# Second query tile of the attention scores as three rounded products, with queries made three units ahead

## The chip, the cores and the metric

The kernel runs on one core of a Trainium2 chip. The metric is the device time of one execution in microseconds (us); lower is better.

## The reference, cut to what matters

One transformer layer with modulation, over x of 16 batches x 256 tokens x 256 features, all in float32. First attention with low-rank projections and 16 heads, then a feed-forward part with a router.

```python
q = rmsnorm(h @ wq_a.T, q_norm_w) @ wq_b.T            # 16 heads of 128 + 64
kv_c, k_pe = split(h @ wkv_a.T)                       # 64 latent + 64 rotary, shared by all heads
q_pe, k_pe = apply_rope(q_pe), apply_rope(k_pe)
k_nope, v = split(rmsnorm(kv_c, kv_norm_w) @ wkv_b.T)
scores = einsum("bqhd,bkhd->bhqk", [q_nope, q_pe], [k_nope, k_pe]) * SCALE
probs = softmax(where(causal, scores, min))           # 256 x 256, causal
x = x + ga * (einsum("bhqk,bkhd->bqhd", probs, v) @ wo.T)
x = x + gb * (h2 + sigmoid(router) * (gelu(h2 @ w1 + b1) @ w2 + b2))
```

## The kernel before

The weights are folded first, so that a head's query meets the 64 latent and the 64 rotary numbers of a key directly: a score is one product over 128 rows. The kernel has three stages. The first normalises x and makes the low-rank query (qn_t), the key (key_t) and the latent (lat) of every batch. The second is the attention, and the third the feed-forward part, one batch after the other.

The attention works on units. A unit u = 8 b + p is a pair of heads p of batch b; there are 8 units to a batch and 128 in all. Every engine has a function attention(b) with a loop over the eight p, in an order written out by hand, and a hardware loop runs it for batches 1 to 14. Batches 0 and 15 are written out, with first and last set. The engines meet in semaphores alone. In each slot p:

- TensorE does scores of unit u (L589), turn_probs of unit u - 2 (transposes, L600), queries of unit u + 2 (ten passes of 256 columns, L568 to L575), and by p one of weigh (probabilities by latents, L617) and project (L448 to L450). The function three makes a product of two float32 operands out of three passes of their rounded high and low parts (hi hi, lo hi, hi lo). The queries and the projection work on such parts already. scores is one full float32 product per query tile: the first tile of 128 queries against 128 keys, the second against all 256.
- VectorE adds the mask and takes the row minimum (masked, L916 and L918), makes the reciprocals of the sums (invert, L944), copies the transposed probabilities of the even head (keep_pt, L937), and does the first part of the rotation of unit u + 2 (rotate, L928 and L929). split_q (L900, L904), split_o (L948) and gate (L956) come once or a few times in a batch.
- ScalarE copies the latent rows of unit u + 1 (latent_rows, L1305 and L1306), copies the other head's transposes (keep_pt, L1326) and takes the exponentials with their sums (exps, L1316). round_q (L1282, L1286), round_o (L1341), swap_key (L1296) and keep_latent come once or a few times in a batch.
- GpSimd finishes the rotation of unit u + 1 (finish_rope, three instructions, L1544 to L1549), scales the probabilities of unit u - 1 (normalise, L1559), and once a batch adds the gated result to x (add_out, L1587).
- SP loads one row of gates a batch. After the attention it loads for the feed-forward part.

queries writes bank 0, and may do so again when latent_rows has read it. scores writes banks 1 and 2, when masked has read them. The query tile has two buffers (p % 2).

## Time and profile before

| | |
|---|---|
| median of 3 runs | 882.59 us (882.51 to 882.74) |
| the profiled execution, its own time | 883.48 us |
| its span | 881.7 us |
| TensorE matmul, busy | 858.1 us, 97% |
| GpSimd, busy | 690.7 us, 78% |
| VectorE, busy | 630.6 us, 72% |
| ScalarE, busy | 621.0 us, 70% |

The span is what the profile shows from the first to the last instruction; the execution's own time has 1.8 us more around it. In the rows below PE is TensorE, PEld its weight load, DVE VectorE, ACT ScalarE, POOL GpSimd. An x8 or x32 behind a line of PE counts passes: a float32 matmul is recorded as two of them. All times are us unless marked ns.

### The profile page before, as it was taken

The page shows a single profiled execution, that of the slowest core. Times are in us where ns is not written, and L with a number is a line of the kernel's source. Part 1 is how long each engine was busy: PE and PEld are TensorE (multiplying, and loading weights), DVE is VectorE, ACT ScalarE, POOL GpSimd, SP SyncE. Part 2 cuts the span into 40 slices and gives each one's busy share as a digit, 9 for nine tenths or more (in the row PEclk, how much of TensorE's full clock was granted, in tenths as well). Part 3 has the DMA queues.
Part 4 walks back from the last instruction along what each step waited for, and adds up shares of the span by engine and source line. Part 5 has one row for each costly group of instructions (what it writes and reads, how often), then busy time and mean ns, then how long its engine had stood idle before and what let it go on. Part 6 is the DMA issues. An engine that isn't in the chain of part 4 may idle for free.

```text
span 881.7 us, 23982 instructions
## 1 busy us (share of the span) xinstructions
PE 858.1 (97%) x6856; PEld 782.6 (89%) x6856; DVE 630.6 (72%) x2704; ACT 621.0 (70%) x2109; POOL 690.7 (78%) x890
## 2 busy tenths in 40 slices
PE   6999999999999999999999999999998999999997
PEld 4677789999899998999989999899987999999997
DVE  6887667676676766767667676676767787777875
ACT  3687778777777777777777777777766655566553
POOL 2888888888988889888898888988887276767663
PEclk9999999999999999999999999999999999999999
DMA  9801000000000000000000000000003012211111
GB/s 316 253 2 45 1 3 8 0 6 0 6 6 0 6 0 6 6 0 6 0 6 6 0 6 0 6 6 0 6 1 115 13 60 59 59 55 46 49 46 42
DMA packets 20159, 27.63 MB, mean 31 GB/s; under 512 B 2240, under 2 KB 16320, under 8 KB 19616
## 3 DMA queue, kind: packets, MB, share of 16 engines
q1 hardware_dynamic: 19040, 26.81, 9.6%
q10 hardware_dynamic: 1056, 0.41, 0.2%
q0 software_dynamic: 32, 0.03, 0.1%
q8 instruction: 14, 0.23, 0.1%
q14 instruction: 17, 0.14, 0.1%
HBM read 22.99 MB, written 4.26 MB: 31 GB/s over the span
## 4 chain that ended last, share of the span: by engine, by line
PE 88%; POOL 4%; DVE 4%; issue 1%; ACT 1%; ACTq 0%; POOLq 0%; DVEq 0%
PE bank L589 18%; PE bank L617 10%; PE bank L448 10%; PE bank L449 10%; PE bank L450 10%; PE bank L600 9%; PE bank L568 3%; PE bank L574 3%; PE bank L569 3%; PE bank L575 3%; PE bank L570 3%; PE bank L486 2%; POOL probs L1559 1%; PE bank L670 1%; POOL rms_r L1500 1%
## 5 line engine op out<-in xcount | busy, mean ns | idle before, releaser
L1559 POOL TENSOR_TENSOR probs<-probs,row_inv 128x256 f32<-128x256 f32 (+1 forms) x256 | 210.1, 842 | 30.2 <-DVE row_inv L944 22.3
L1316 ACT ACTIVATE probs<-scored,row_min 128x128 f32<-128x128 f32 (+1 forms) x512 | 226.1, 445 | 1.2
L1326 ACT ACTIVATE pt<-bank 128x384 f32<-128x384 f32 x128 | 63.1, 493 | 117.9 <-PE bank L600 117.9
L916 DVE CUSTOM_DVE_ANT_0 scored<-bank,mask_pad 128x128 f32<-128x128 f32 x256 | 73.4, 287 | 99.4 <-issue 88.8
L1547 POOL TENSOR_TENSOR query<-pe_rot,pe_cos 64x256 f32<-64x256 f32 x128 | 92.9, 726 | 31.9 <-ACT query L1306 26.6
L589 PE MATMUL bank<-key_t,query 128*128 (+2 forms) x512 | 108.6, 335 | 1.7 <-POOL query L1549 1.6
L918 DVE CUSTOM_DVE_ANT_0 scored<-bank,mask_pad 128x256 f32<-128x256 f32 x256 | 107.4, 420 | 0.0
L600 PE MATMUL bank<-ident,probs 128*128 128x128 f32 x768 | 105.7, 274 | 1.5 <-DVE pt L937 1.0
L600 PEld LDWEIGHTS bank<-ident,probs 128*128 128x128 f32 x768 | 90.2, 141 | 17.8 <-POOL probs L1559 5.9
L589 PE MATMUL bank<-key_sw,query 128*128 (+2 forms) x512 | 104.7, 327 | 0.0
L1549 POOL TENSOR_TENSOR query<-pe_rot,pe_cos 64x256 f32<-64x256 f32 x128 | 94.1, 735 | 10.1
L1544 POOL TENSOR_TENSOR pe_rot<-pe_rot,rope 128x256 f32<-128x256 f32 x128 | 94.1, 735 | 9.8 <-DVE pe_rot L929 7.2
L1316 ACT ACTIVATION_READ_ACCUMULATOR probs<-scored,row_min 128x1 f32 x512 | 96.8, 189 | 0.0
L617 PE MATMUL bank<-pt,lat_now 128*64 128x256 f32 (+1 forms) x1024 | 90.3, 329 | 0.0
L928 DVE TENSOR_TENSOR pe_cos<-bank,rope 128x256 f32<-128x256 f32 x128 | 54.4, 425 | 48.8 <-PE bank L575 34.5
L568 PE MATMUL bank<-q_hi,wq_hi 128*128 128x256 f32 x256 | 83.1, 324 | 1.7 <-ACT query L1306 1.7
L617 PEld LDWEIGHTS bank<-pt,lat_now 128*64 128x64 f32 x1024 | 64.1, 137 | 22.8
L589 PEld LDWEIGHTS bank<-key_sw,query 128*128 128x128 f32 x512 | 77.3, 191 | 6.6
L1048 DVE TENSOR_TENSOR act_lo<-act_full,act_hi 128x512 fp32r<-128x512 f32 x64 | 60.4, 946 | 22.0 <-ACT act_full L1440 21.6
L448 PE MATMUL bank<-wq_hl,act_hi 128*128 128x256 f32 x256 | 73.6, 288 | 2.6 <-DVE act_lo L1048 2.5
L589 PEld LDWEIGHTS bank<-key_t,query 128*128 128x128 f32 x512 | 67.5, 190 | 8.5 <-issue 5.3
L448 PE MATMUL bank<-wout_hi,o_hi 128*128 128x256 f32 x256 | 72.6, 284 | 1.6 <-DVE o_lo L948 1.6
(168 smaller groups left out, 2692.3 us busy)
## 6 DMA issues: line engine op xcount, KB each, us to landing
mod_h<-mod_rows SPq DMA_DIRECT2D x16, 256.0 KB, 3.5
out_x<-f_out SPq DMA_DIRECT2D x15, 256.0 KB, 2.2
x_sb<-in_L_attn_hidden_states SPq DMA_DIRECT2D x3, 1024.0 KB, 15.5
mod_g<-mod_rows SPq DMA_DIRECT2D x16, 128.0 KB, 2.9
gate_a<-mod_rows SPq DMA_DIRECT2D x16, 128.0 KB, 2.9
qn_t<-in_L_ffn_w SPq DMA_DIRECT2D x2, 1024.0 KB, 7.6
wqn_nat<-in_wqn_rows SPq DMA_DIRECT2D x1, 1536.0 KB, 14.5
wmod_late<-in_L_wmod SPq DMA_DIRECT2D x1, 1024.0 KB, 12.5
```

The source lines that it names most:

```text
L448: mm(out_ap, lh, rh, start=start, stop=False, **kw)
L449: mm(out_ap, ll, rh, start=False, stop=False, **kw)
L568: mm(dst[tile], wq_hi0[:, w[tile]], q_hi0[:, :], start=(tile == 0), stop=False, skip_group_check=True)
L589: last = mm(bank[1 + j][:, q0:q0 + n], query[:, p % 2, j * S + q0:j * S + q0 + P], key, start=(q0 == 0), stop=True, skip_group_check=True)
L600: last = nc.tensor.transpose(bank[3 + j][:, n * P:n * P + P], probs[:, p % 2, j, n * P:n * P + P], ident[:, :])
L617: last = mm(bank[5 + i // 2][64 * j:64 * j + 64, (i % 2) * S + S - n:(i % 2) * S + S], lat_now[:, k * KL:k * KL + KL], pt[:, i, j, c0:c0 + ...
L918: v.tensor_tensor_reduce(out=o[:, P:SCORE], in0=s[:, P:SCORE], in1=mask_pad[:, :], scale=-SCALE, scalar=3.0e38, op0=ALU.add, op1=ALU.min, ...
L1316: last = a(probs[:, p % 2, j, c], scored[:, p % 2, j, c], ACT.Exp, scale=-1.0, bias=row_min[:, p % 2, n:n + 1], accum_out=row_sum[:, p % 2 ...
L1544: g.tensor_tensor(pe_rot[:, p % 2, :], pe_rot[:, p % 2, :], rope[:, S:2 * S], ALU.mult).then_inc(pool_step, 1)
L1547: g.tensor_tensor(query[0:64, p % 2, S:2 * S], pe_rot[0:64, p % 2, :], pe_cos[0:64, p % 2, :], ALU.add).then_inc(pool_step, 1)
L1549: g.tensor_tensor(query[64:128, p % 2, 0:S], pe_rot[64:128, p % 2, :], pe_cos[64:128, p % 2, :], ALU.add).then_inc(a_query, 1)
L1559: last = g.tensor_tensor(part, part, inv[:, :, t:t + 1].broadcast_to([P, 2, n]), ALU.mult)
```

## The change

The scores of the second query tile are made of three rounded products instead of one full one. ScalarE rounds the second tile of a unit's queries (round_late) and VectorE subtracts to get the rest (split_late), each one instruction of 128x256 a unit. The keys of a batch are rounded and split in halves too (round_key on ScalarE in p = 1, split_key on VectorE in p = 3 and 4, each twice a batch), into tiles key_hi and key_lo with two buffers that share room with act_full. The first query tile stays a full product. TensorE does near_scores, then turn_probs, then far_scores, then weigh, and the queries after it, now for unit u + 3. The query tile gets four buffers; the fourth shares room with mod_g, so SP loads mod_g after the last scores. VectorE's slot has a new order: keep_pt first, masked in two parts with split_o between, then split_late of unit u + 1, the rotation of unit u + 3, and the reciprocal of the unit itself, not of the one before. On ScalarE the slot begins with round_late of unit u + 1, and latent_rows is for unit u + 2. keep_pt and round_o stand before or after latent_rows, by p. GpSimd normalises first and then finishes the rotation of unit u + 2. Before the attention stage there are one more block of queries, its rotation and latent rows, and the first roundings and splits.

```diff
@@ sync
             for slot in range(2):
                 load_h(slot, slot)
-                load_g(slot, slot)
...
+            sp.wait_ge(a_score, 2 * NP * B)
+            for slot in range(2):
+                load_g(slot, slot)
@@ tensor
-            def scores(b, p, first=False):
+            def near_scores(b, p, first=False):
                 u = NP * b + p
                 pe.wait_ge(a_query, u + 1)
+                pe.wait_ge(a_latq, u + 1)
...
-                    for q0, n in ((0, P), (P, S)):
-                        key = (key_t[:, bass.ds(b * S, n)], key_sw[:, bass.ds((b % 2) * S, n)])[j]
-                        last = mm(bank[1 + j][:, q0:q0 + n], query[:, p % 2, j * S + q0:j * S + q0 + P], key,
-                                  start=(q0 == 0), stop=True, skip_group_check=True)
+                    key = (key_t[:, bass.ds(b * S, P)], key_sw[:, bass.ds((b % 2) * S, P)])[j]
+                    mm(bank[1 + j][:, 0:P], query[p % 4][:, j * S:j * S + P], key, start=True, stop=True, skip_group_check=True)
+
+            def far_scores(b, p):
+                u = NP * b + p
+                pe.wait_ge(a_late, u + 1)
+                if p == 0:
+                    pe.wait_ge(k_split, 2 * (b + 1))
+                for j in range(2):
+                    cols = bass.ds((b % 2) * 2 * S + j * S, S)
+                    last = three(bank[1 + j][:, P:SCORE], (late_hi[:, p % 2, j, :], late_lo[:, p % 2, j, :]),
+                                 (key_hi[:, cols], key_lo[:, cols]), False, True, skip_group_check=True)
                     last.then_inc(a_score, 1)
@@ tensor, attention
-                    scores(b, p, first and p == 0)
+                    near_scores(b, p, first and p == 0)
...
                         turn_probs(*before(b, p, 2))
-                    if p + 2 < NP:
-                        queries(b, p + 2)
-                    elif not last:
-                        queries(b + 1, p + 2 - NP)
+                    far_scores(b, p)
                     if p % 4 == 1 and (not first or p >= 5):
                         weigh(*group(b, p, 5))
+                    if p + 3 < NP:
+                        queries(b, p + 3)
+                    elif not last:
+                        queries(b + 1, p + 3 - NP)
@@ vector
+            def split_key(b, half):
+                dve.wait_ge(k_hi_done, 2 * b + half + 1)
...
+                v.tensor_tensor(key_lo[:, cols], src, key_hi[:, cols].bitcast(F32), ALU.subtract).then_inc(k_split, 1)
+
+            def split_late(b, p):
+                u = NP * b + p
+                dve.wait_ge(a_late_hi, u + 1)
+                src = query[p % 4].rearrange("p (j n) -> p j n", j=2)[:, :, P:S]
+                v.tensor_tensor(late_lo[:, p % 2, :, :], src, late_hi[:, p % 2, :, :].bitcast(F32), ALU.subtract).then_inc(a_late, 1)
@@ vector, attention (the whole slot after the change, but for the last batch's own work)
+                    if p == 5 and not last:
+                        split_q(b + 1, 0)
+                    if not first or p >= 2:
+                        keep_pt(*before(b, p, 2))
...
+                    masked(b, p, 0)
                     if p % 4 in (2, 3) and (not first or p >= 6):
                         split_o(*group(b, p, 4 + p % 4), p % 4 - 2)
...
+                    masked(b, p, 1)
+                    if p + 1 < NP:
+                        split_late(b, p + 1)
...
+                    if p % 4 == 1:
+                        if p == 5 and not last:
+                            split_q(b + 1, 1)
+                        invert(b, p)
+                    if p + 3 < NP:
+                        rotate(b, p + 3)
...
+                    if p in (4, 5) and not first:
+                        gate(b - 1, p - 4)
+                    if p in (3, 4) and not last:
+                        split_key(b + 1, p - 3)
+                    if p % 4 != 1:
+                        invert(b, p)
@@ scalar
+            def round_late(b, p):
+                u = NP * b + p
+                act.wait_ge(a_query, u + 1)
+                act.wait_ge(a_latq, u + 1)
+                if not isinstance(b, int) or u >= 2:
+                    act.wait_ge(a_score, 2 * (u - 1))
+                src = query[p % 4].rearrange("p (j n) -> p j n", j=2)[:, :, P:S]
+                a(late_hi[:, p % 2, :, :], src, ACT.Copy).then_inc(a_late_hi, 1)
@@ gpsimd, finish_rope
-                pool.wait_ge(a_latq, u + 1)
+                if not isinstance(b, int) or u >= 4:
+                    pool.wait_ge(a_score, 2 * (u - 3))
@@ gpsimd, attention
-                    if p + 1 < NP:
-                        finish_rope(b, p + 1)
...
                     if not first or p >= 1:
                         normalise(b, p - 1) if p else normalise(b - 1, NP - 1)
+                    if p + 2 < NP:
+                        finish_rope(b, p + 2)
```

## Rows read from the trace of the kernel before

**Rows 1.** Busy time by stretch: PE, PEld, DVE, ACT, POOL (instructions), PEclk, DMA share, GB/s.

```profile
70.00:150.00 80.00, 76.27 (x564) 65.54 (x563) 54.69 (x268) 61.42 (x230) 67.47 (x102) 1.00 0.05 15
...
300.00:400.00 100.00, 100.00 (x823) 91.86 (x823) 68.20 (x351) 76.19 (x269) 86.27 (x112) 1.00 0.01 3
...
640.00:680.00 40.00, 35.93 (x289) 31.50 (x289) 29.18 (x133) 25.95 (x91) 34.63 (x45) 1.00 0.19 63
```

**Rows 2.** Chain of waits, 300 to 345 us: start, duration (us), what.

```profile
301.29 1.31 PE bank L589 x8
302.60 0.66 PE bank L600 x6
303.25 0.12 PE bank L568
...
305.15 1.31 PE bank L589 x8
...
312.23 2.75 PE bank L617 x32
...
338.16 1.31 PE bank L589 x8
```

**Rows 3.** Waits, 225 to 600 us: total us, times, longest us.

```profile
ACT pt L1326 <- PE bank L600: 72.2, 82, 1.3
...
POOL query L1547 <- ACT query L1306: 17.3, 40, 0.7
```

**Rows 4.** Timeline of VectorE in one unit (p = 7): start, duration (us), instruction.

```profile
301.99 0.28 DVE L916 CUSTOM_DVE_ANT_0 scored<-bank,mask_pad 128x128 f32<-128x128 f32 x1 [1.19 <-issue]
...
303.29 0.66 DVE L948 TENSOR_TENSOR o_lo<-bank,o_hi 128x512 fp32r<-128x512 f32 x1
...
303.87 0.55 DVE L937 COPY pt<-bank 128x384 f32<-128x384 f32 x1
...
304.48 0.42 DVE L928 TENSOR_TENSOR pe_cos<-bank,rope 128x256 f32<-128x256 f32 x1
...
304.82 0.45 DVE L929 STREAM_SHUFFLE pe_rot<-bank 128x256 f32<-128x256 f32 x1
```

**Rows 5.** Timeline of ScalarE in the same unit.

```profile
303.29 0.50 ACT L1326 ACTIVATE pt<-bank 128x384 f32<-128x384 f32 x1 [0.98 <-PE bank L600]
...
303.68 0.39 ACT L1316 ACTIVATE probs<-scored,row_min 128x128 f32<-128x128 f32 x1
...
305.43 0.36 ACT L1305 ACTIVATE query<-bank 64x256 f32<-64x256 f32 x1
```

**Rows 6.** Timeline of GpSimd in the same unit.

```profile
300.53 1.27 POOL L1587 TENSOR_TENSOR x_sb<-x_sb,gated 128x512 f32 x1
301.96 0.73 POOL L1544 TENSOR_TENSOR pe_rot<-pe_rot,rope 128x256 f32<-128x256 f32 x1 [0.17 <-POOL x_sb L1587]
...
304.40 1.61 POOL L1559 TENSOR_TENSOR probs<-probs,row_inv 128x256 f32<-128x256 f32 x2
305.97 0.73 POOL L1544 TENSOR_TENSOR pe_rot<-pe_rot,rope 128x256 f32<-128x256 f32 x1
```

**Rows 7.** Subtractions of two SBUF operands on VectorE, and GpSimd beside them.

```profile
L900 DVE TENSOR_TENSOR q_lo<-qn_t,q_hi 128x256 fp32r<-128x256 f32 x10 | 4.1, 411 | 0.0
...
L904 DVE TENSOR_TENSOR q_lo<-qn_t,q_hi 64x128 fp32r<-64x128 f32 x2 | 0.6, 286 | 0.0
...
258.75 1.09 DVE L904 TENSOR_TENSOR q_lo<-qn_t,q_hi 64x128 fp32r<-64x128 f32 x2 [0.69 <-ACT q_hi L1286]
...
257.14 1.82 POOL L1559 TENSOR_TENSOR probs<-probs,row_inv 128x256 f32<-128x256 f32 x2
258.92 0.77 POOL L1544 TENSOR_TENSOR pe_rot<-pe_rot,rope 128x256 f32<-128x256 f32 x1
```

**Rows 8.** Groups by line, ScalarE, 225 to 600 us: busy us, mean ns, idle before.

```profile
L1282 ACT ACTIVATE q_hi<-qn_t 128x256 fp32r x10 | 4.2, 417 | 0.0
```

**Rows 9.** Timeline of GpSimd after the attention stage.

```profile
692.25 1.01 POOL L1564 TENSOR_TENSOR f_rstd<-f_var,half_neg 128x2 f32<-128x2 f32 x1 [10.21 <-DVE f_var L1015]
```

More of the change, by code:

```diff
@@ L177, in adaln_layer @@
         pt = sb("pt", [P, 4, 2, SCORE], F32, a_ctx)
-        query = sb("query", [P, 2, 2 * S], F32, a_ctx)
+        query_n = sb("query_n", [P, 3, 2 * S], F32, a_ctx)
+        query = [query_n[:, n, :] for n in range(3)] + [query_3[:, :]]
         pe_cos = sb("pe_cos", [P, 2, S], F32, a_ctx)
@@ L708, in _ @@
             turn_k(B - 2)
+            queries(0, 2)
             attention(0, first=True)
@@ L992, in attention @@
                         low_w(1)
-                    if p == 4 and not first:
-                        gate(b - 1, 0)
-                    if p == 5 and not last:
-                        split_q(b + 1, 0)
-                        split_q(b + 1, 1)
             def chain(b, n, ins):
@@ L1091, in _ @@
             rotate(0, 1)
+            for half in range(2):
+                split_key(0, half)
+            split_late(0, 0)
+            rotate(0, 2)
             base = step[0]
@@ L1351, in attention @@
                     if p + 1 < NP:
-                        latent_rows(b, p + 1)
+                        round_late(b, p + 1)
                     elif not last:
-                        latent_rows(b + 1, 0)
-                    if p % 4 in (2, 3) and (not first or p >= 6):
+                        round_late(b + 1, 0)
+                    if (not first or p >= 2) and p % 4 == 1:
+                        keep_pt(*before(b, p, 2))
+                    if p % 4 == 2 and (not first or p >= 6):
+                        round_o(*group(b, p, 4 + p % 4), p % 4 - 2)
+                    if p + 2 < NP:
+                        latent_rows(b, p + 2)
+                    elif not last:
+                        latent_rows(b + 1, p + 2 - NP)
+                    if (not first or p >= 2) and p % 4 == 0:
+                        keep_pt(*before(b, p, 2))
+                    if p % 4 == 3 and (not first or p >= 7):
                         round_o(*group(b, p, 4 + p % 4), p % 4 - 2)
@@ L1358, in attention @@
                         keep_latent(b)
-                    if not first or p >= 2:
+                    if (not first or p >= 2) and p % 4 in (2, 3):
                         keep_pt(*before(b, p, 2))
@@ L1363, in attention @@
                     exps(b, p, 0)
-                    if p in (0, 4) and not last:
-                        swap_key(b + 1, p // 4)
-                    if p == 5 and not last:
+                    if p in (0, 1) and not last:
+                        swap_key(b + 1, p)
+                    if p == 4 and not last:
                         round_q(b + 1, 0)
+                    exps(b, p, 1)
+                    if p == 4 and not last:
                         round_q(b + 1, 1)
-                    exps(b, p, 1)
+                    if p == 1 and not last:
+                        for half in range(2):
+                            round_key(b + 1, half)
                     if last and p >= NP - 2:
@@ L1410, in _ @@
                     swap_key(0, b - 7)
+                if b == B - 2:
+                    for half in range(2):
+                        round_key(0, half)
+            round_late(0, 0)
             keep_q(B - 2)
             keep_latent(0)
+            latent_rows(0, 1)
             attention(0, first=True)
@@ L1629, in _ @@
                     limited_gates((4, 5, 6, 8, 9, 10, 11).index(b))
+            finish_rope(0, 1)
             attention(0, first=True)
```

78 lines of the change are left out of this document (49 added, 29 removed).

## The prediction, made before the changed kernel ran

> **What bounds the kernel now.** I read the busy time by stage first. In the attention stage TensorE is busy for the whole of 300 to 400 us, with the clock at 1.00, while GpSimd is busy for 86.3, ScalarE for 76.2 and VectorE for 68.2 of the 100 us [rows 1]. Then the chain of waits. Between 300 and 345 us it is made of TensorE alone, one matmul line after the other without a hole, and a batch of eight units lasts 338.16 - 301.29 = 36.87 us [rows 2]. Third, the waits of the same stage: the other engines wait for TensorE (ScalarE 72.2 us for the transposes) or for each other, and no wait of TensorE's matmuls is large enough to be listed [rows 3]. So in this stage time taken from TensorE comes off the end, until another engine is out of slack. The two ends of the stage differ: TensorE is busy for 76.3 of 80 us at the start and 35.9 of 40 us at the end [rows 1].
>
> **What TensorE saves.** A unit's scores are 8 passes in 1.31 us for four instructions, of 128, 256, 128 and 256 columns. Six passes of the transposes, 128 columns each, take 0.66, so 0.11 each [rows 2]. The first-tile scores are four such passes, 0.44; the second-tile scores are the other 1.31 - 0.44 = 0.87. In their place come six rounded passes of 256 columns. From the first pass of the queries at 303.25 to the next scores at 305.15 there are sixteen of that kind (ten of the queries, six of the projection): 1.90 / 16 = 0.119 each [rows 2]. Six make 0.71. The saving is 0.16 (0.156 unrounded) a unit, 1.25 a batch, 20.0 over 128 units. A batch of TensorE work becomes 36.87 - 1.25 = 35.62. The bounds of this term: the new passes load a new weight each time, as the sixteen do, so I see no reason for more; if each took 0.145 the saving would be gone.
>
> **What the other engines get.** Eight late roundings and two key roundings a batch go to ScalarE. The nearest row is the rounding of 128x256 from SBUF, 0.417 [rows 8]; 10 x 0.42 = 4.2. Its busy share now is 28.1 of 36.87 a batch, so 32.3 of 35.6. VectorE gets ten subtractions of 128x256 with both inputs in SBUF. The same shape, once a batch in this stage (q_lo's first part), takes 0.411 [rows 7], 4.1 a batch, on top of 25.1. Its bound from above: the pair of half-size subtractions takes 0.286 each in the first 90 us, but 1.09 for both at 258.75 while GpSimd works, so 0.25 is added to each [rows 7]; with 0.66 for each new one it is 6.6, total 31.7 of 35.6 (below: 29.2). GpSimd gets nothing new. Its cycle in a unit is 305.97 - 301.96 = 4.01, and the addition to x takes 1.43 once a batch (300.53 to 301.96) [rows 6]: 8 x 4.01 + 1.43 = 33.5. It loses its short wait for the latent rows (17.3 us in 375, [rows 3]), because that wait goes to TensorE and ScalarE, where the rows are there a unit earlier.
>
> GpSimd does pay for VectorE's two-input work. Its normalisation takes 1.61 (304.40) and 1.82 at 257.14, where the 128x256 subtraction ran beside it [rows 6, 7]: 0.21 lost. From below, its product beside the smaller pair took 0.77 at 258.92 and takes 0.73 at 301.96 [rows 6, 7]: 0.04 lost. Ten more subtractions cost it 0.4 to 2.1 a batch, and a batch comes to 33.9 to 35.6 beside TensorE's 35.62. I take 0.15 each: 35.0. TensorE still bounds, by very little. The Trainium skill's page "SBUF — State Buffer", section "Who interferes with whom", says that a VectorE instruction with two SBUF inputs contends with a GpSimd one that reads SBUF, and that whichever starts second is held until the first is done. By that rule the trace agrees in kind, and its full length is the rival below that ends slower.
>
> **Where the order bites.** The changed slots of TensorE are 0.156 shorter: 3.71 without a weighing, where now 305.15 - 301.29 = 3.86 is spent. VectorE's slot: masks with the reciprocal 303.29 - 301.99 = 1.30, the o_lo split 0.58, the pt copy 0.61, the rotation 0.34 + 0.45 [rows 4], then the late split. In p = 3 that is 1.30 + 0.58 + 0.61 + 0.79 + 0.41, and 0.41 for a key split: 4.10 (4.60 with contention). In p = 4 it is 3.86 (4.36), with the gate at 0.34 in place of the o_lo split. Both are over 3.71, so VectorE enters p = 5 late. I follow it: far scores of the first head are done 1.5 after the slot of p = 3 begins; masks, split, late split, rotation, key split and reciprocal end at about 5.0, 1.25 into p = 4; by the sum above it is 1.4 late in p = 5, then q_lo first part 0.41, pt 0.61, masks 1.21, late split 0.41, q_lo second part 1.09: done 5.1 after the slot's start. TensorE wants it for the low-order queries of the next batch after first-tile scores, transposes and second-tile scores (0.44 + 0.66 + 0.71 = 1.81), the weighing's 2.75 [rows 2] and six query passes, 0.71: 5.3. No wait without contention; with 0.25 on each of the five splits in p = 3 to 5 it is done at 6.4 and TensorE waits 1.1. I take 0.3, nearer to the lower end because the one full-size row, 0.411, shows no such addition. What is late next is the rotation of that unit, which still has a slot in hand.
>
> ScalarE's slot begins late for the same reason: exponentials 1.75 a unit and the pt copy 0.39 [rows 5], then the late rounding 0.42 and the latent copies 2 x 0.38 before the next queries may overwrite their bank. The exponentials of a short slot end about 0.6 into the next; 0.6 + 0.42 + 0.78 = 1.8, and the queries come at the same 1.81. In p = 2, after the two key roundings, it is some 0.2 late. Queued behind the late rounding (which waits for GpSimd's rotation) are just these latent copies and the exponentials. I take 0.1 a batch, with bounds 0 and 0.4. Together 0.4 a batch.
>
> **Ends.** One more query block stands before the first scores, and the late rounding and split of unit 0 stand on the way to its second tile; about 1 us more. After that the first units are paced by GpSimd's 4.01 and not by TensorE, so I count no gain in the first batch. At the end three slots have no queries, and the reciprocal stands in its own unit's slot; about 1 us less. I set the two against each other. On SP's queue the two mod_g loads, and behind them the next mod_h load, now wait for the last score. They land in some 3 us, and the first statistic for batch 2 starts on GpSimd at 692.25 after 10.2 us of waiting [rows 9], so nothing waits for them. If that cover were gone the price is 3 us once.
>
> **Sum.** 15 batches x (1.25 - 0.40) = 12.75. The profiled execution took 883.48 (span 881.7); 883.48 - 12.75 = 870.7. It stands 0.89 above the median of the runs, so the forecast is 869.8, call it 870.
>
> **Rivals.** (a) No new waits: the late work is hidden by the lead of three units and all 20 us come, 862.6, or 863. For it: the sum of each engine is under TensorE's. Against: slots 3 and 4 of VectorE are not. (b) Larger waits: contention at its upper row on each split and ScalarE's 0.4, net 0 to 0.4 a batch, 877 to 882. Against: the full-size row of 0.411 [rows 7] beside a GpSimd that is 86% busy. (c) GpSimd becomes the bound, and it ends slower. Its batch is 33.5 + 0.2 + 10 x, where x is what each new subtraction costs it. Over x = 0.19 it passes TensorE's 35.6; over 0.31 it passes the present 36.87; at 0.36, between that point and the whole 0.41 of a subtraction, a batch is 37.3, 0.45 x 15 = 7 us slower, 889. For it: 0.21 is seen once a batch. Against: the smaller pair costs hardly anything. (d) The rounded passes do not run at 0.119 between the 128-column ones, and the six cost 0.87 or more: the change does not do what it says. At 0.18 each it would be 128 x 0.21 = 27 us slower. Against: sixteen rounded passes follow the transposes now at full pace.
>
> **Chances.** Forecast (866 to 875) 0.50; (a) 0.20; (b) 0.17; (c) 0.09; (d) 0.04. The measurement tells a change from none at about 0.2%, 1.8 us. Faster is the forecast, (a) and most of (b): 0.83; same 0.04; slower 0.13. The range leaves out (c), (d) and the last of (b): 862 to 880.
>
> **What would show it.** In the profile after: the batch between 35.6 and 36.9 us; second-tile passes at 0.119; TensorE idle before low-order queries once a batch, released by VectorE's q_lo, and small waits before queries released by ScalarE's latent copies; VectorE's late split between 0.41 and 0.66; GpSimd over 93% busy; the normalisation above 1.61 on average. Wrong would be: TensorE waiting before scores for GpSimd's query in most units (then rival c), the late split far over 0.66, or no waits at all (rival a).

## The result, and the profile after

The changed kernel takes 905.43 us (median of 4 runs, 904.83 to 906.66) against 882.66 us of the kernel before (4 runs on the same chip, 882.51 to 883.35). The ratio is 1.0254, with a 95% interval of 1.0242 to 1.0266: 22.8 us slower, where 12.7 us faster was forecast. The time lies outside the range and on the other side of no change.

Busy time by stretch, columns as in [rows 1]:

```profile
70.00:150.00 80.00, 71.50 (x571) 64.15 (x572) 63.85 (x282) 67.31 (x241) 67.50 (x98) 1.00 0.03 10
300.00:400.00 100.00, 97.97 (x853) 90.25 (x849) 82.00 (x366) 87.17 (x290) 85.96 (x110) 1.00 0.01 4
...
670.00:680.00 10.00, 8.09 (x57) 7.60 (x57) 6.15 (x30) 5.67 (x20) 9.45 (x13) 0.83 0.00 2
690.00:700.00 10.00, 6.20 (x31) 5.90 (x32) 6.75 (x15) 5.96 (x16) 4.96 (x6) 0.66 0.40 134
```

TensorE is no longer busy throughout: 97.97 of 100 us in place of 100.00. VectorE went from 68.2 to 82.0, ScalarE from 76.2 to 87.2; GpSimd stayed at 86. Waits from 225 to 600 us, columns as in [rows 3]:

```profile
POOL probs L1656 <- DVE row_inv L988: 34.0, 49, 1.2
DVE row_inv L988 <- ACT probs L1393: 23.8, 20, 2.0
...
ACT query_n L1382 <- DVE pe_rot L973: 8.4, 10, 0.9
...
ACT late_hi L1373 <- POOL query_n L1646: 7.7, 20, 0.5
...
PE bank L593 <- DVE q_lo L935: 6.1, 10, 0.6
PEld bank L587 <- ACT query_n L1383: 5.8, 28, 0.3
```

The large wait of [rows 3], ScalarE's for TensorE's transposes (72.2 us), is gone. In its place stand waits for VectorE, and TensorE waits once a batch for q_lo, 0.6 us each time.

One row per kernel gives the whole account. The addition to x runs once a batch. The register instruction ahead of it starts 14 times in the hardware loop, and the row gives its first and last start:

In the kernel before:

```profile
L1587 POOLq FUSED_REGOPS  x14: 65/65/65, 151.5 to 630.5; - x14
```

In the changed one:

```profile
L1684 POOLq FUSED_REGOPS  x14: 65/65/65, 157.1 to 646.8; - x14
```

The first start is 5.6 us later. Over the 13 batches between: 479.0 and 489.7 us, so 36.85 and 37.67 us a batch, +10.7. From the last to the end of the span (881.7 and 903.0): 251.2 and 256.2, +5.0. The sum is the 21.3 us between the spans. So half of the loss was made in the steady batches, and half at the two ends.

Part of the 5.0 us behind the last addition is likely TensorE's clock. In the kernel before, the granted clock is 1.00 in every stretch of 5 us from 650 to 710 us. In the changed one it is 0.83 from 670 to 680 us and 0.66 from 690 to 700 us (the two last rows above), which is at times the lower of TensorE's two levels, 1.2 instead of 2.4 GHz. It falls behind an idle time of 1.91 us and one of 3.97 us:

```profile
668.47 0.28 PE L588 MATMUL bank<-q_hi,wq_lo 128*128 128x256 f32 x1
668.58 0.28 PE L589 MATMUL bank<-q_hi,wq_hl 128*128 128x256 f32 x1
...
673.98 0.39 PE L587 MATMUL bank<-q_hi,wq_hi 128*128 128x256 f32 x1 [1.91 <-ACT query_n L1383]
...
674.81 0.41 PE L588 MATMUL bank<-q_hi,wq_lo 128*128 128x256 f32 x1
675.02 0.41 PE L589 MATMUL bank<-q_hi,wq_hl 128*128 128x256 f32 x1
```

There the passes follow one another at 0.21 us in place of 0.12. Set against the same matmuls at the full clock, the two stretches at the lower clock are 1.3 and 2.2 us longer. That is an estimate from the timeline, and an upper bound for the share of the clock in the 5.0 us, since a later wait may cover some of it. No run separates the two.

The length of a unit, from its first first-tile score to that of the next unit, in TensorE's timeline of one batch:

| us | p=0 | 1 | 2 | 3 | 4 | 5 | 6 | 7 |
|---|---|---|---|---|---|---|---|---|
| before | 3.87 | 6.05 | 4.68 | 3.86 | 3.88 | 5.99 | 4.68 | 3.86 |
| changed | 4.03 | 5.93 | 4.56 | 3.79 | 3.92 | 6.80 | 4.75 | 3.86 |
| both narrow (below) | 3.81 | 5.93 | 4.56 | 3.79 | 3.70 | 5.94 | 4.74 | 3.86 |

The timelines of the changed kernel around p = 5 (start, duration, instruction, and in brackets the idle time before it), first VectorE:

```profile
333.79 0.43 DVE L950 TENSOR_TENSOR late_lo<-query_n,late_hi 128x256 fp32r<-128x256 f32 x1
...
335.74 0.98 DVE L943 TENSOR_TENSOR key_lo<-key_sw,key_hi  x1
336.64 0.17 DVE L988 RECIPROCAL row_inv<-row_sum 128x4 f32<-128x4 f32 x1
336.73 0.39 DVE L931 TENSOR_TENSOR q_lo<-qn_t,q_hi 128x256 fp32r<-128x256 f32 x1
...
338.63 0.92 DVE L950 TENSOR_TENSOR late_lo<-query_n,late_hi 128x256 fp32r<-128x256 f32 x1
339.47 1.61 DVE L935 TENSOR_TENSOR q_lo<-qn_t,q_hi 64x128 fp32r<-64x128 f32 x2
```

GpSimd:

```profile
333.90 0.92 POOL L1640 TENSOR_TENSOR pe_rot<-pe_rot,rope 128x256 f32<-128x256 f32 x1
...
335.70 0.73 POOL L1646 TENSOR_TENSOR query_n<-pe_rot,pe_cos 64x256 f32<-64x256 f32 x1
336.95 1.64 POOL L1656 TENSOR_TENSOR probs<-probs,row_inv 128x256 f32<-128x256 f32 x2 [0.52 <-DVE row_inv L988]
338.55 0.72 POOL L1640 TENSOR_TENSOR pe_rot<-pe_rot,rope 128x256 f32<-128x256 f32 x1
339.35 0.79 POOL L1644 TENSOR_TENSOR query<-pe_rot,pe_cos 64x256 f32<-64x256 f32 x1
```

And TensorE, which waits for the end of VectorE's last row above:

```profile
341.14 0.39 PE L593 MATMUL bank<-q_lo,wq_hi 128*128 128x256 f32 x1 [0.59 <-DVE q_lo L935]
```

Two cases of one pair stand here. At 333.79 VectorE's subtraction starts ahead of GpSimd's product: it takes 0.43, and the product 0.92 in place of 0.73. At 338.55 the product starts first: it takes 0.72, and the subtraction 0.92. So the one that is second pays. By the Trainium skill ("SBUF — State Buffer", section "Who interferes with whom") VectorE's second SBUF input uses the read port that it shares with GpSimd, and the engine that issues second is blocked until the other is done. The trace agrees on who pays; held to the end of the other's row, the two would have taken about 1.05 us each, and they took 0.92. The first part of q_lo at 336.73 starts in GpSimd's idle 0.52 us before 336.95 and takes 0.39. Its row of before, 0.411 [rows 7], is another case: at 257.65 the subtraction starts inside the normalisation of 257.14, ahead of the second of its two instructions (one takes 0.62 alone), and it is the normalisation that pays, 1.82 in place of 1.61.

### The profile page after: what moved, and what is told of

The parts are those of the page before. It is cut to its first block, busy times and chain, and to the rows that moved or that the text cites. A ratio compares the mean times of both kernels' runs of the same rounds, so it can differ in the third digit from the quotient of the medians.

```text
span 903.0 us, 25469 instructions
## 1 busy us (share of the span) xinstructions
PE 860.6 (95%) x7112; PEld 794.2 (88%) x7112; DVE 725.9 (80%) x2864; ACT 695.1 (77%) x2269; POOL 697.6 (77%) x890
## 4 chain that ended last, share of the span: by engine, by line
PE 72%; DVE 12%; issue 5%; POOL 3%; ACT 3%; DVEq 1%; DMA 1%; ACTq 0%; SPq 0%; POOLq 0%
PE bank L467 12%; PE bank L468 11%; PE bank L469 11%; PE bank L629 7%; PE bank L646 5%; PE bank L608 5%; PE bank L587 5%; PE bank L593 4%; PE bank L594 3%; PE bank L589 3%; PE bank L588 3%; DVE q_lo L935 2%; PE bank L505 2%; DVE late_lo L950 1%; DVE pe_rot L973 1%
## 5 line engine op out<-in xcount | busy, mean ns | idle before, releaser
L1656 POOL TENSOR_TENSOR probs<-probs,row_inv 128x256 f32<-128x256 f32 (+1 forms) x256 | 207.0, 829 | 64.2 <-DVE row_inv L988 59.4
L1393 ACT ACTIVATE probs<-scored,row_min 128x128 f32<-128x128 f32 (+1 forms) x512 | 228.6, 447 | 23.1 <-DVE row_min L962 19.8
L1640 POOL TENSOR_TENSOR pe_rot<-pe_rot,rope 128x256 f32<-128x256 f32 x128 | 100.5, 785 | 0.7 <-DVE pe_rot L973 0.6
L981 DVE COPY pt<-bank 128x384 f32<-128x384 f32 x128 | 70.3, 550 | 31.4 <-PE bank L629 30.3
L587 PE MATMUL bank<-q_hi,wq_hi 128*128 128x256 f32 x256 | 82.4, 322 | 10.7 <-ACT query_n L1383 8.4
L646 PEld LDWEIGHTS bank<-pt,lat_now 128*64 128x64 f32 x1024 | 64.1, 137 | 22.8
L467 PE MATMUL bank<-key_hi,late_hi 128*128 (+1 forms) x256 | 82.7, 323 | 0.0
L467 PE MATMUL bank<-wout_hi,o_hi 128*128 128x256 f32 x256 | 76.0, 297 | 5.1 <-DVE o_lo L992 5.1
L1644 POOL TENSOR_TENSOR query_n<-pe_rot,pe_cos 64x256 f32<-64x256 f32 x96 | 70.3, 732 | 12.3 <-POOL pe_rot L1640 9.2
L1646 POOL TENSOR_TENSOR query_n<-pe_rot,pe_cos 64x256 f32<-64x256 f32 x96 | 73.0, 761 | 7.5
L1099 DVE TENSOR_TENSOR act_lo<-act_full,act_hi 128x512 fp32r<-128x512 f32 x64 | 60.5, 947 | 21.8 <-ACT act_full L1536 21.5
L593 PE MATMUL bank<-q_lo,wq_hi 128*128 128x256 f32 x256 | 67.9, 287 | 9.1 <-DVE q_lo L935 9.1
L467 PE MATMUL bank<-h_hi,wq_hi 128*128 128x256 f32 x256 | 72.7, 284 | 1.0 <-DVE h_lo L1094 1.0
L468 PE MATMUL bank<-wout_hi,o_lo 128*128 128x256 f32 x256 | 72.9, 285 | 0.0
## 6 DMA issues: line engine op xcount, KB each, us to landing
wmod_late<-in_L_wmod SPq DMA_DIRECT2D x1, 1024.0 KB, 12.3
```

Of the source, the lines that this page charges most:

```text
L467: mm(out_ap, lh, rh, start=start, stop=False, **kw)
L468: mm(out_ap, ll, rh, start=False, stop=False, **kw)
L587: mm(dst[tile], wq_hi0[:, w[tile]], q_hi0[:, :], start=(tile == 0), stop=False, skip_group_check=True)
L593: mm(dst[tile], wq_hi0[:, w[tile]], q_lo0[:, :], start=False, stop=False, skip_group_check=True)
L646: last = mm(bank[5 + i // 2][64 * j:64 * j + 64, (i % 2) * S + S - n:(i % 2) * S + S], lat_now[:, k * KL:k * KL + KL], pt[:, i, j, c0:c0 + ...
L1393: last = a(probs[:, p % 2, j, c], scored[:, p % 2, j, c], ACT.Exp, scale=-1.0, bias=row_min[:, p % 2, n:n + 1], accum_out=row_sum[:, p % 2 ...
```

## The experiments

All times are medians of at least 4 runs, beside runs of the kernel before on the same chip (medians 882.3 to 883.4). "Batch" is worked out from the two starts of the row shown above, which every kernel has. The kernels whose roundings or subtractions are narrowed, and `late_from_psum`, compute scores with stale or missing low or high parts; the added instructions of the last four change nothing in the output.

### What the new work costs in the new order

**Subtractions on one column** (`narrow_splits`), those of the keys in the same way.

```
...
-v.tensor_tensor(late_lo[:, p % 2, :, :], src, late_hi[:, p % 2, :, :].bitcast(F32), ALU.subtract).then_inc(a_late, 1)
+n = P if isinstance(b, int) and u < 2 else 1
+v.tensor_tensor(late_lo[:, p % 2, :, 0:n], src[:, :, 0:n], late_hi[:, p % 2, :, 0:n].bitcast(F32), ALU.subtract).then_inc(a_late, 1)
```

> The subtractions of the late queries and the keys work on one column instead of all from batch 0 unit 2 (keys: batch 2) on; the rest of the low parts is left out, so this is no attention of full precision. Theory A, the time is lost because VectorE is late: its batch loses about 8 x 0.5 + 1.0 us of work, the 0.9 us wait for q_lo in p = 5 goes, a batch comes to 36.0 to 36.6 us instead of 37.66, and the whole to 880 to 890. Theory B, ScalarE or the new order is what is late: a batch stays over 37.2 and the whole over 897.

Measured: 888.65 us, ratio 1.0059 (1.0042 to 1.0076), batch 36.61. The width of VectorE's subtractions cost 1.06 us a batch, 16.8 us in all. With them narrow the kernel still isn't faster than the kernel before. But narrow isn't gone. The late split now has one column per head, and the group of six of its eight units, 225 to 600 us, still takes

```profile
L953 DVE TENSOR_TENSOR late_lo<-query_n,late_hi 128x2 fp32r<-128x2 f32 x60 | 30.0, 500 | 0.0
```

0.50 us on average, where the shortest one takes 0.16: two columns are held as 256 are. So 1.06 us is what the width costs, and less than what the subtractions cost.

**Roundings on one column too** (`narrow_both`), those of the keys in the same way.

```
-src = query[p % 4].rearrange("p (j n) -> p j n", j=2)[:, :, P:S]
-a(late_hi[:, p % 2, :, :], src, ACT.Copy).then_inc(a_late_hi, 1)
+n = P if isinstance(b, int) and u < 2 else 1
+src = query[p % 4].rearrange("p (j n) -> p j n", j=2)[:, :, P:P + n]
+a(late_hi[:, p % 2, :, 0:n], src, ACT.Copy).then_inc(a_late_hi, 1)
```

> The changed kernel with both the roundings on ScalarE and the subtractions on VectorE of the late query part (from the third unit on) and of the keys (from the third batch on) on one column in place of 128 or 256, so that the far scores are those of stale operands; instructions, waits and order are those of the changed kernel. Theory 1 (what is left of the loss in the steady batches, about 1.0 us per batch with narrow subtractions, is ScalarE's added work): a batch of 35.7 to 35.9 us, and 876 to 880 us. Theory 2 (it is the order and its waits, not the work of ScalarE): a batch of 36.4 to 36.7 us, as with the narrow subtractions alone, and 885 to 889 us.

Measured: 883.17 us (10 runs), ratio 1.0002 (0.9993 to 1.0012), batch 36.32: neither of the two. ScalarE's width was worth 0.29 us a batch. A batch with all of TensorE's saving and the new work narrowed is still 0.70 above the 35.62 worked out for TensorE. The hold of the narrow subtractions is still in it (0.41 us on average in the six units, 225 to 600 us). A batch is nevertheless 0.53 us shorter than before, 6.9 over 13. The ends take most of that back: the first addition to x comes 2.1 us later than in the kernel before, and from the last one to the end of the span it is 3.4 us more, with TensorE's granted clock at 0.50 from 670 to 680 us. TensorE's own rows in it (start, duration), in p = 1 and in p = 3:

```profile
312.20 0.39 PE L587 MATMUL bank<-q_hi,wq_hi 128*128 128x256 f32 x1
312.42 0.28 PE L588 MATMUL bank<-q_hi,wq_lo 128*128 128x256 f32 x1
...
318.49 0.82 PE L629 MATMUL bank<-ident,probs 128*128 128x128 f32 x6
319.06 0.36 PE L467 MATMUL bank<-key_hi,late_hi 128*128 x1
319.27 0.28 PE L468 MATMUL bank<-key_hi,late_lo 128*128 x1
319.38 0.28 PE L469 MATMUL bank<-key_lo,late_hi 128*128 x1
...
319.86 0.28 PE L587 MATMUL bank<-q_hi,wq_hi 128*128 128x256 f32 x1
```

The rounded passes follow one another at 0.12, as forecast. Six of them take 0.80 and not 0.71, since behind the first one, which follows full-precision passes, the next starts only after 0.21. The kernel before pays that step too, but at the queries. Behind the weighing of p = 1 and 5 it is now paid a second time (312.20 to 312.42).

**Roundings narrow, subtractions full** (`narrow_rounds`): the edit of the roundings alone.

> The changed kernel with the roundings of the late query part (from the third unit on) and of the keys (from the third batch on) on ScalarE narrowed to one column, but with all subtractions on VectorE at full width; the far scores are then those of partly stale operands. With the subtractions already narrow, narrowing the roundings as well brought 5.5 us (888.65 to 883.17 us). Theory 1 (VectorE's stretched subtractions end the chain as long as they are there, and ScalarE's work shows only when they are gone): 903 to 906 us. Theory 2 (rounding and subtraction stand in one chain, rounding, subtraction, far scores, so each adds on its own): 899 to 901 us.

Measured: 902.54 us, ratio 1.0214 (1.0197 to 1.0231), batch 37.44: 2.9 us below the changed kernel, between the theories. ScalarE's share counts partly while VectorE is late. VectorE's late split is longer here, 0.72 us on average in the six units.

**The late subtraction reads PSUM** (`late_from_psum`).

```
-src = query[p % 4].rearrange("p (j n) -> p j n", j=2)[:, :, P:S]
-v.tensor_tensor(late_lo[:, p % 2, :, :], src, late_hi[:, p % 2, :, :].bitcast(F32), ALU.subtract).then_inc(a_late, 1)
+src = s[:, P:SCORE].rearrange("p (j n) -> p j n", j=2)
+v.tensor_tensor(late_lo[:, p % 2, :, :], src, late_hi[:, p % 2, :, :].bitcast(F32), ALU.is_ge).then_inc(a_late, 1)
```

It stands between the last two masks, where `s` is the second head's scores in PSUM.

> The changed kernel with the subtraction of the late query part, which reads two operands of SBUF, replaced by a comparison of the same shape and place that reads its first operand from PSUM (the scores of the far part), so that the far scores' low part is 0 or 1. Theory 1 (the long subtractions, 0.64 to 0.68 us on average against 0.41 to 0.42 at their shortest, are a contention between VectorE's two operands of SBUF and GpSimd's reads): the instruction takes 0.40 to 0.45 us throughout, a batch takes 37.1 to 37.4 us, and the time is 896 to 901 us. Theory 2 (the length is the instruction's own, whatever it reads): 0.6 us or more, 37.6 to 37.8 us and 904 to 907 us.

Measured: 893.11 us, ratio 1.0115 (1.0099 to 1.0132), batch 36.97. Groups of VectorE's instructions in the changed kernel, 225 to 600 us (busy us, mean ns, idle before):

```profile
L950 DVE TENSOR_TENSOR late_lo<-query_n,late_hi 128x256 fp32r<-128x256 f32 x60 | 40.9, 682 | 0.0
...
L935 DVE TENSOR_TENSOR q_lo<-qn_t,q_hi 64x128 fp32r<-64x128 f32 x20 | 16.0, 801 | 0.1
```

The same in this one:

```profile
L950 DVE TENSOR_TENSOR late_lo<-bank,late_hi 128x256 fp32r<-128x256 f32 x81 | 33.9, 419 | 0.0
...
L935 DVE TENSOR_TENSOR q_lo<-qn_t,q_hi 64x128 fp32r<-64x128 f32 x20 | 12.4, 622 | 0.1
```

One operand less from SBUF, and the instruction takes 0.42 throughout instead of 0.68, at full width. p = 5 fell to 5.93 us, as far as with narrow work. 12.3 us came back although the instruction kept its 256 columns; the narrow subtractions, still held, brought 16.8 (with those of the keys narrowed as well). The place moved by one instruction too, and the operation is a comparison, so what the operand alone is worth isn't separated here. The last two kernels below separate it, in the old order.

### The order without the new work

**The order alone** (`order_alone`).

```
-last = three(bank[1 + j][:, P:SCORE], (late_hi[:, p % 2, j, :], late_lo[:, p % 2, j, :]),
-             (key_hi[:, cols], key_lo[:, cols]), False, True, skip_group_check=True)
+key = (key_t[:, bass.ds(b * S, S)], key_sw[:, bass.ds((b % 2) * S, S)])[j]
+last = mm(bank[1 + j][:, P:SCORE], query[p % 4][:, j * S + P:j * S + S], key, start=False, stop=True,
+          skip_group_check=True)
```

The calls of `round_late`, `round_key`, `split_late` and `split_key` go, with the waits for them.

> The changed kernel with the new order, the lead of three units, the four query buffers and the later loads, but the rectangle of the second query tile as one full product of 256 columns, as before: no rounding, no subtractions, no rounded passes. TensorE then has the matmuls of the kernel before. Theory 1 (in the steady batches the order alone costs nothing, at the start and in the last batch it costs what the changed kernel lost there, 3.7 and about 5 us): a batch of 36.9 to 37.0 us and 889 to 893 us. Theory 2 (the losses at the ends come from the new chain rounding, subtraction, far scores, and not from the order): 36.9 us and 882 to 885 us. Theory 3 (the order holds the queue of an engine in the steady batches too): a batch above 37.2 us and more than 895 us.

Measured: 894.43 us, ratio 1.0123 (1.0106 to 1.0139). Batch 37.19, +0.34; up to the first row 4.6 us later, behind the last 1.8. The same matmuls cost 11.7 us more in the new order with a lead of three. In the steady batches theory 1 missed, and the kernel stands just short of theory 3's bounds: a third of a microsecond goes in p = 5, 6, 7, 0 (6.10, 4.75, 3.93, 3.96). Waits from 225 to 600 us:

```profile
DVE row_inv L985 <- ACT probs L1381: 45.0, 71, 2.0
DVE pe_cos L969 <- PE bank L594: 33.7, 41, 1.3
ACT query_n L1370 <- DVE pe_rot L970: 32.1, 20, 1.6
```

VectorE stands at the reciprocal until ScalarE has the row sums, and the rotation behind it is late for ScalarE. At the start TensorE waits before the first scores for the third query block:

```profile
88.03 0.39 PE L587 MATMUL bank<-q_hi,wq_hi 128*128 128x256 f32 x1 [2.01 <-ACT query_n L1371]
```

**The third query set later** (`third_query_later`): `queries(0, 2)` behind the first unit's far scores, `rotate(0, 2)` behind the first masks.

> The changed kernel, complete, but with the third query set of the first batch behind the first unit's scores on TensorE (and its rotation behind the first masks on VectorE), in place of ahead of the first unit. In the changed kernel TensorE stands 2.01 us for it before the first scores. Theory 1 (the lead of three is built up ahead of the first scores and paid there): the first scores 2 us sooner and 903 to 904 us. Theory 2 (the wait only moves behind the first unit, since the same chain of latent rows and rotation has to run before the second and third units): 905 to 906 us.

Measured: 906.85 us, ratio 1.0273 (1.0255 to 1.0290). The first scores came at 85.60 instead of 89.01, the second at 93.70 instead of 92.15: the wait moved, as theory 2 said. The time is 1.4 us above that of the changed kernel, but the two intervals overlap, so no more is shown than that moving it gained nothing.

**The FFN weights' loads sooner** (`weights_sooner`). SP issues both loads ahead of its wait for the last batch's gate, instead of behind it.

> SP issues the two loads of the feed-forward weights before the wait for the last batch's gate, not behind it. Theory: the 6 us lost in the last batch are 3.5 us of ScalarE's wait for w1 and what follows; the whole gains 3 to 6 us, 899 to 902. Rival: the last batch is late by its own chain and this wait is hidden behind it; less than 1 us.

Measured: 904.70 us, ratio 1.0244 (1.0227 to 1.0262): 0.7 us less, where theory 1 had 3 to 6, and the interval overlaps with that of the changed kernel. In the changed kernel ScalarE had waited for that load:

```profile
690.43 1.15 ACT L1477 ACTIVATE wq_hi<-qn_t 128x512 fp32r<-128x512 f32 x2 [3.52 <-DMA qn_t<-in_L_ffn_w]
```

The wait went; but TensorE's wait for o_lo at that place (3.97 us) turned into one for h_lo two steps on, also VectorE's:

```profile
689.34 0.39 PE L468 MATMUL bank<-wout_hi,o_hi 128*128 128x256 f32 x1 [1.12 <-DVE o_lo L993]
695.35 0.58 PE L468 MATMUL bank<-h_hi,wq_hi 128*128 128x256 f32 x1 [3.24 <-DVE h_lo L1095]
```

Behind these 3.24 us of idle time TensorE's granted clock is 0.50 from 695 to 700 us, and the passes follow at 0.21. So the slow stretch moved along with the wait.

### Attempts to take VectorE's work out of the way

**q_lo's second part to the head of p = 5** (`q_lo_first`).

> The second part of q_lo moves from the end of VectorE's slot p = 5 to its head. Theory A, the 0.9 us that TensorE waits in p = 5 come from the place of this work behind masks and late split: they go, 14 x 0.7 to 0.9 = 10 to 13 us, whole 892 to 896. Rival: VectorE is late by the sum of its work; then the wait moves to the masks or the next rotation and less than 4 us come back.

Measured: 919.92 us, ratio 1.0415 (1.0397 to 1.0432), batch 38.58. Worse than either theory: TensorE's wait for q_lo went, and the 1.68 us of its second part stood ahead of the pt copy and the masks, which everything else needs.

**q_lo's second part in p = 1, with two buffers** (`q_two_buffers`).

```
-q_hi1 = sb("q_hi1", [P, S], F32R, a_ctx)
-q_lo1 = sb("q_lo1", [P, S], F32R, a_ctx)
+q_hi1 = sb("q_hi1", [P, 2 * S], F32R, a_ctx)
+q_lo1 = sb("q_lo1", [P, 2 * S], F32R, a_ctx)
...
-                        if p == 5 and not last:
-                            split_q(b + 1, 1)
...
+                    if p == 1 and not last:
+                        split_q(b + 1, 1)
```

ScalarE rounds that part in p = 0 in place of p = 4.

> The changed kernel, complete, with two buffers for the second part of the rounded and low query latents, so that this part of the next batch can be rounded in the first unit (p = 0) and split at the end of the second (p = 1), instead of in p = 4 and p = 5. The two subtractions (0.80 us each there) leave p = 5, the unit that was 0.9 us too long, and lie in p = 1, which showed nothing to lose. Theory 1 (VectorE is late in p = 5 by these two instructions): p = 5 falls from 6.80 to between 5.95 and 6.15 us, a batch from 37.66 to 36.8 to 37.0 us, the time to 893 to 896 us. Theory 2 (VectorE's sum of work in a batch is what counts, the wait only turns up in another unit, as it did when this part went to the head of p = 5): 37.5 us or more and 903 us or more.

Measured: 914.31 us, ratio 1.0355 (1.0338 to 1.0372), batch 37.97. p = 5 came down to 5.94, as theory 1 said, and p = 2 went from 4.56 to 5.54, p = 0 from 4.03 to 4.31. And q_lo's first part, in its old place among VectorE's instructions but now behind the start of one of GpSimd's, doubled:

```profile
L931 DVE TENSOR_TENSOR q_lo<-qn_t,q_hi 128x256 fp32r<-128x256 f32 x10 | 8.7, 874 | 0.0
```

So the wait isn't the fault of one unit: the work went late in this place too, theory 2.

**Rotation ahead of the reciprocal in p = 1 and 5** (`rotate_first`).

> The changed kernel, complete, with the rotation ahead of the reciprocal of the row sums on VectorE in the units p = 1 and p = 5 too, where the changed kernel has the reciprocal ahead. Theory 1 (VectorE stands at the reciprocal, up to 2 us, until ScalarE has the sums, and the rotation behind it is what ScalarE's latent rows and TensorE's next queries wait for): 0.2 to 0.6 us less per batch, 897 to 902 us. Theory 2 (GpSimd's normalising comes too late then, and what TensorE transposes with it): 905 to 912 us.

Measured: 935.13 us, ratio 1.0589 (1.0571 to 1.0607), batch 39.66, far past even theory 2's range. In 225 to 600 us GpSimd waits 43.7 us for row_inv, in place of 34.0, its rotation follows late, and ScalarE waits 31.5 for it. The place of the reciprocal that looked like a loss in the table of waits was the better one.

### The same added work in the old order

Four kernels put one VectorE instruction more per unit into the kernel before. Nobody waits for its result.

```
 masked(b, p)
+if not last:
+    v.tensor_tensor(extra[:, p % 2, :], rope[:, 0:S], rope[:, S:2 * S], ALU.subtract)
```

**Behind the masks** (`before_plus_sub`).

> The kernel before with one more instruction per unit on VectorE, right behind the masks: a subtraction of two 256-column operands of SBUF into a buffer of its own, that waits for nothing and that nobody waits for (not in the last batch). Theory 1 (in the order before VectorE has room for 0.4 to 0.7 us per unit, so that it isn't VectorE's work as such but the chain rounding, subtraction, far scores in one unit that costs the time): a batch of 36.8 to 37.0 us and 882 to 885 us. Theory 2 (VectorE's work delays what TensorE waits for in any order): a batch above 37.3 us and 889 us or more.

Measured: 899.77 us, ratio 1.0191 (1.0174 to 1.0208), batch 37.96: 17 us, theory 2.

**Behind the rotation** (`sub_at_end`).

> The kernel before with the same added instruction on VectorE as in the run with one behind the masks (a subtraction of two 256-column operands of SBUF that nobody waits for), but at the end of the unit, behind the rotation. There it cost 17.0 us (1.1 us per batch), of which the row of o_lo showed a part: it stood ahead of the low part that the output projection waits for. Theory 1 (the place decides: behind the rotation nothing that TensorE waits for stands behind it before VectorE's idle time): 882 to 886 us. Theory 2 (the amount of VectorE's work, or its stretching of GpSimd's instructions, decides): 893 us or more. In between: both.

Measured: 888.77 us, ratio 1.0066 (1.0050 to 1.0083), batch 37.20, all of it in p = 1 (6.39 us). Between the theories, nearer to the first: the place decides two thirds, though the instruction is longer here.

**Between the last two masks, from SBUF and from PSUM** (`sub_sbuf`, `sub_psum`; the second has `s[:, P:SCORE]` as its first operand).

> The kernel before with one added instruction per unit on VectorE between the last two masks (a subtraction of two 256-column operands of SBUF into a buffer of its own, which nobody waits for; not in the last batch). It stands one instruction ahead of where the run that cost 17.0 us had it. Theory 1 (the stretching by GpSimd's reads of SBUF, 0.58 us in place of 0.42 on average there, is what turns the work into waits of TensorE): 895 to 901 us. Theory 2 (its place behind the masks was what cost): below 890 us.

> The same added instruction at the same place of the kernel before, but its first operand is the scores in PSUM. Theory 1 (the stretching of the two-operand form of SBUF is most of the cost): the instruction takes 0.42 us throughout and the time is 3 to 10 us below that of its twin that reads SBUF. Theory 2 (only the amount counts, 0.42 us per unit ahead of what TensorE waits for): within 2 us of the twin.

Measured: 907.43 us (ratio 1.0280, 1.0263 to 1.0297) and 893.81 us (1.0124, 1.0107 to 1.0141), batches 38.50 and 37.58. The instruction's group, 225 to 600 us, in the one:

```profile
L922 DVE TENSOR_TENSOR extra<-rope 128x256 fp32r<-128x256 f32 x77 | 43.1, 560 | 0.0
```

And in the other:

```profile
L922 DVE TENSOR_TENSOR extra<-bank,rope 128x256 fp32r<-128x256 f32 x80 | 33.6, 420 | 0.0
```

At the same place and of the same shape, 0.42 us that nothing stretches costs 11.5 us, and the SBUF operand another 13.6 us, more than either theory gave. The instruction is 0.14 us longer by it on average. Both halves of the cause are there in the old order: the amount of VectorE's work ahead of what TensorE waits for, and the hold by GpSimd. The waits of the first of the two show where it ends:

```profile
POOL probs L1564 <- DVE row_inv L949: 29.1, 29, 1.3
...
PEld bank L451 <- DVE o_lo L953: 8.3, 19, 0.5
...
ACT query L1310 <- DVE pe_rot L934: 7.0, 19, 0.4
```

## Why the prediction was wrong

- **What bounds before**: TensorE, with every pass in a closed row. Right, but read too far. "Until another engine is out of slack" was judged by sums of busy time, 25.1 of 36.87 us for VectorE. One free-standing instruction of 0.42 us per unit, 3.4 a batch, costs 0.73 us a batch there (37.58 - 36.85, `sub_psum`). VectorE's slack isn't at the places where work was added.
- **What TensorE saves, 0.156 a unit**: right in kind. A unit without a weighing is 3.70 at best in place of 3.86, with both kinds of work narrow. The second change from full-precision to rounded passes in p = 1 and 5 was left out, about 0.1 us each by the step from 0.12 to 0.22 between their starts.
- **Durations of the subtractions, 0.41 to 0.66**: mis-sized, and by the payer. 0.411 was the row of a subtraction that starts ahead of one of GpSimd's instructions, which then pays. The prediction read that rightly and took it for the general case, with 0.41 for VectorE and 0.15 for GpSimd. Most of the late splits are held instead: they take 0.68 on average in six of the eight units, up to 1.0, the pair of q_lo in p = 5 takes 1.61 where 1.09 was taken, and the second key split 0.98. VectorE pays 0.22 to 0.26 us per late split. For GpSimd the price is small. Its product, before and after:

```profile
L1544 POOL TENSOR_TENSOR pe_rot<-pe_rot,rope 128x256 f32<-128x256 f32 x81 | 59.6, 735 | 6.2 <-DVE pe_rot L929 4.4 <-POOL x_sb L1587 1.8
L1640 POOL TENSOR_TENSOR pe_rot<-pe_rot,rope 128x256 f32<-128x256 f32 x80 | 62.6, 782 | 0.0
```

  Its other instructions stayed within 0.03 us, and the sum of a unit grew by 0.05.
- **Where the order bites**: the step that failed. The waits were put at 0.4 us a batch, which left 0.85 of TensorE's 1.25 us; measured are 37.67 - 35.62 = 2.05. By the experiments:

| us a batch | forecast (bounds) | measured | by |
|---|---|---|---|
| VectorE's subtractions, their width | 0.3 (0 to 1.1) | 1.06 | changed - `narrow_splits` |
| ScalarE's roundings, their width | 0.1 (0 to 0.4) | 0.29 | `narrow_splits` - `narrow_both` |
| what is left: order, the second change to rounded passes, the hold of the narrow subtractions | none | 0.70 | `narrow_both` - 35.62 |

  The place of the largest wait was named rightly (low-order queries in p = 5, released by q_lo), and 6.80 - 5.94 = 0.86 us was inside its bounds. But the first term came near its upper bound, the second at three times its size, and a third one, that had no term, was 0.70. Of this 0.34 shows with the old matmuls too (`order_alone`), and about 0.2 are the two changes to rounded passes, an estimate from the steps above. The rest isn't separated.
- **Ends, set to zero**: the forecast's 15 batches of 0.85 put one of them ahead of the first addition to x and one behind the last; measured are 5.6 and 5.0 us lost. 4.6 of the first and 1.8 of the second come with the order alone. That there was "about 1 us more" for the third query block is 2.01 in its wait alone, and four further waits of TensorE for the latent rows, of 0.68 to 1.49 us, follow in the first units. At the end, TensorE's waits for the last units' chains through ScalarE and VectorE are shown, and behind them the lower clock, up to 3.5 us by the estimate above. The prediction had no term for the clock. Taking the w1 load out of the chain moved the wait and the slow stretch.
- **SP's queue, "nothing waits"**: for the mod_g loads no wait showed. The queue's other loads, w1 and w2, came late behind the gate, which had moved in VectorE's order; the prediction didn't follow them. Taking them ahead brought 0.7 us, which the intervals don't tell from none.
- **Rivals**: that GpSimd becomes the bound (c) is false, it stayed at 86% busy. That the rounded passes are slow (d) is false, 0.12 us. (b) had the right mechanism, larger waits, and stopped at a net of zero because it took no more than 0.25 for contention and no price for the order. The kernel ended past it. 0.13 was given to "slower", by (c) and (d), and neither of them is what made it slower.
- **What the sum says**: of the 35.4 us between forecast and result 21.8 are the 13 batches (10.7 + 13 x 0.85), 6.4 the head, 5.8 the tail, and 1.4 the difference of profiled executions to medians.

Open is what in the order alone costs each of its 0.34 us (the reciprocal's place is in it, but swapping it was worse). Open is also how the cost of the subtractions divides between the hold and the amount in the new order, since `late_from_psum` moved its instruction by one place and no kernel leaves out the subtractions while it keeps the rounded passes. And no run shows what the end would take at the full clock. No version here beats the kernel before: with both kinds of new work narrowed the new order just reaches it.

## What to carry to other kernels

Where one engine's row is closed, don't judge the others by their sums. For each instruction that is added, list what stands behind it in its queue and how late that may be; a free-standing one, 0.42 us by itself, cost between 0.35 and 1.65 us a batch of eight depending on place and operands. An operand's memory is part of an instruction's price: look at the rows of that form at several places beside a busy GpSimd, not at one, and see which of the two started first. Making it narrow doesn't take the hold away, so a narrowed instruction shows only what its width costs. And price the order by itself (a kernel with the new order and the old work) before its benefit is added.

## What the runs showed of the hardware

- Two operands of SBUF on VectorE beside a GpSimd that reads SBUF: 0.42 us becomes 0.56 to 0.73 on average, up to 1.0. With two columns in place of 256 it was still 0.41 to 0.50 on average (`narrow_both`, `narrow_splits`), with 0.16 the shortest. The other engine pays where it is second (GpSimd's 1.82 us in place of 1.61 [rows 7]). And q_lo's first part took 1.26 us on average at its place in `sub_at_end`, three times its 0.41:

```profile
L903 DVE TENSOR_TENSOR q_lo<-qn_t,q_hi 128x256 fp32r<-128x256 f32 x10 | 12.6, 1262 | 0.0
```

- With one operand in PSUM the same shape takes 0.42 us at all places (`late_from_psum`: 419 ns over 81, `sub_psum`: 420 ns over 80), and the masks, which read PSUM and one SBUF operand, 0.42 in every kernel.
- TensorE's first rounded pass behind full-precision ones takes 0.36 us, and the next one starts 0.20 to 0.22 after it, where 0.12 is usual in all these timelines.
- TensorE's granted clock fell from 1.00 at the end of the changed kernel's attention stage, to 0.83 and 0.66 in two stretches of 10 us, each time behind an idle time of TensorE (1.91 and 3.97 us). In the kernel before it stays at 1.00 there, though TensorE is busy for only 7.15 us of 670 to 680. The mean over the whole span is 0.989 to 0.998 in all executions of the changed kernel and its variants, and 0.999 or 1.000 in those of the kernel before and of the four with an added instruction.
